# Edge sums of a graph attention layer: node numbers broadcast through DRAM, and rings of six buffers

### Which function is being tuned?

```python
h = (x_flat @ W_gat).reshape(M, HEADS, NUM_EXPERTS)          # 4 heads x 4 experts
e = leaky_relu(a_src[src] + a_dst[dst], 0.2)
ee = exp(e - e_max[dst])
denom = segment_sum(ee, dst, M)
agg = segment_sum(h[src] * (ee / (denom[dst] + 1e-16))[:, :, None], dst, M)
```

### What was edited?

The local numbers of a turn (128 x 32) are stored to DRAM and read back to all 128 partitions as one row of 4096. There each partition compares the row with its own number, which gives node x edge (`nodes`) directly. The scores are multiplied from it, and its transpose edge x node (`hot`) is what ScalarE copies from PSUM and the sums use. The rings of gathered rows and source numbers have six buffers, the others two or three. The order of work within a turn changes on PE, ScalarE and VectorE. SyncE's 192 turns are written out one by one. `D["locals"]` is a DRAM tensor of three such rows.

```diff
--- before.py
+++ after.py
...
+    DEEP = 6
...
-        got, hot, turned = three("got", [P, T, RUN, UROW]), three("hot", [P, P, N], BF16), sb("turned", [P, N, P], BF16)
-        places = sb("places", [P, P, N], BF16)
+        got = [sb(f"got{k}", [P, T, RUN, UROW]) for k in range(DEEP)]
+        lows = [sb(f"lows{k}", [P, P * N], BF16) for k in range(2)]
+        nodes, hot = [sb(f"nodes{k}", [P, P, N], BF16) for k in range(2)], three("hot", [P, N, P], BF16)
+        local = [sb(f"local{k}", [P, N], BF16) for k in range(2)]
-        msg, parts = sb("msg", [P, N, ROW]), three("parts", [P, N, 3 * ROW], BF16)
+        msg, parts = [sb(f"msg{k}", [P, N, ROW]) for k in range(2)], three("parts", [P, N, 3 * ROW], BF16)
...
         @block.sync
         def _(sp):
+            def turn(it):
+                slot = D["locals"][it % 3]
+
+                sp.wait_ge(local_ready, it + 1)
+                sp.dma_start(slot.rearrange("(e n) -> e n", n=N), local[it % 2][:, :]).then_inc(local_kept, 16)
+                at_least(sp, nodes_ready, 2 * (it - 1))
+                sp.wait_ge(local_kept, 16 * (it + 1))
+                sp.dma_start(lows[it % 2][:, :], slot.partition_broadcast(P)).then_inc(lows_in[it % 2], 16)
...
             sp.dma_start(steps[:, :], D["unit_steps"].rearrange("(p t) c -> p (t c)", p=P)).then_inc(loaded, 16)
+            for it in range(TURNS):
+                turn(it)
...
         @block.gpsimd
         def _(pool):
             def turn(it, u, k):
                 pool.wait_ge(src_ready, it + 1)
-                at_least(pool, msg_ready, it - 2)
+                at_least(pool, msg_ready, it - DEEP + 1)
                 pool.sem_inc(begun, 1)
                 for t in range(T):
                     pool.indirect_dma_start(got[u][:, t, :, :].rearrange("e k c -> e (k c)"), None, D["rows"],
...
             def scores(it, u):
                 dst = blocks_of(nc, mybir.EngineType.PE, K.dst_blocks, it * T, T)
+                pe.wait_ge(nodes_ready, 2 * (it + 1))
...
                 for t in range(T):
-                    pe.wait_ge(t_used, T * it + t + 1)
                     for r in range(RUN):
-                        ins = pe.matmul(d_view(u)[:, t * RUN + r, :], turned[:, t * RUN + r, :],
+                        ins = pe.matmul(d_view(u % 3)[:, t * RUN + r, :], nodes[u % 2][:, :, t * RUN + r],
                                         K.dst_parts[:, bass.ds(dst[t], 1), :].rearrange("p a c -> p (a c)"), start=True,
                                         stop=True)
                 ins.then_inc(d_done, 1)
+            def turn_nodes(it, u):
+                for t in range(T):
+                    at_least(pe, t_used, T * it + t - 1)
+                    for r in range(RUN):
+                        ins = pe.transpose(ps_t[t % 2][:, r, :], nodes[u % 2][:, :, t * RUN + r], K.ident_b[:, :])
+                    ins.then_inc(t_done, 1)
+
             def sums(it, u):
+                pe.wait_ge(t_used, T * (it + 1))
                 pe.wait_ge(parts_ready, it + 1)
                 at_least(pe, s_used, it - 2)
...
-                        ins = pe.matmul(ps_s[u][:, t, 0:3 * ROW], hot[u][:, :, t * RUN + r],
-                                        parts[u][:, t * RUN + r, :], start=r == 0, stop=r == RUN - 1)
+                        ins = pe.matmul(ps_s[u % 3][:, t, 0:3 * ROW], hot[u % 3][:, t * RUN + r, :],
+                                        parts[u % 3][:, t * RUN + r, :], start=r == 0, stop=r == RUN - 1)
...
             def turn(it, u, k):
                 if alive(it + 2):
-                    turn_hot(it + 2, (u + 2) % 3)
+                    scores(it + 2, u + 2)
+                    turn_nodes(it + 2, u + 2)
                 sums(it, u)
-                if alive(it + 2):
...
         @block.scalar
@@ -1261,42 +1274,46 @@
                 act.activation(src[u][:, :], K.unit_idx[:, bass.ds(it * T, T)], ACT.Copy)
                 act.drain().then_inc(src_ready, 1)
-            def turn_copy(it):
-                at_least(act, d_done, it)
-                for t in range(T):
+            def turn_copy(it, u, tiles):
+                at_least(act, s_done, it - 2)
+                for t in tiles:
                     act.wait_ge(t_done, T * it + t + 1)
-                    act.activation(turned[:, t * RUN:(t + 1) * RUN, :], ps_t[t % 2][:, :, :],
+                    act.activation(hot[u % 3][:, t * RUN:(t + 1) * RUN, :], ps_t[t % 2][:, :, :],
                                    ACT.Copy).then_inc(t_used, 1)
...
             def turn(it, u, k):
-                if alive(it + 3):
-                    act.wait_ge(gathered[u], 16 * T * (k + 1))
-                    sources(it + 3, u)
+                m, p = msg[u % 2], parts[u % 3]
+                if alive(it + 1):
+                    weigh(it + 1, u + 1)
                 act.wait_ge(msg_ready, it + 1)
                 at_least(act, s_done, it - 2)
-                act.activation(parts[u][:, :, 0:ROW], msg[:, :, :], ACT.Copy).then_inc(high_ready, 1)
+                act.activation(p[:, :, 0:ROW], m[:, :, :], ACT.Copy).then_inc(high_ready, 1)
+                if alive(it + 1):
+                    turn_copy(it + 1, u + 1, (T - 1,))
                 act.wait_ge(rest_ready, it + 1)
-                act.activation(parts[u][:, :, ROW:2 * ROW], msg[:, :, :], ACT.Copy).then_inc(mid_ready, 1)
+                act.activation(p[:, :, ROW:2 * ROW], m[:, :, :], ACT.Copy).then_inc(mid_ready, 1)
                 if alive(it + 2):
-                    turn_copy(it + 2)
-                if alive(it + 1):
-                    act.wait_ge(parts_ready, it + 1)
-                    weigh(it + 1)
+                    turn_copy(it + 2, u + 2, range(T - 1))
+                if alive(it + DEEP):
+                    act.wait_ge(gathered[u], 16 * T * (k + 1))
+                    sources(it + DEEP, u)
...
-            for it in range(3):
+            for it in range(DEEP):
...
-            def one_hot(it, u, half):
-
-                part = slice(half * N // 2, (half + 1) * N // 2)
-                dve.tensor_tensor(hot[u][:, :, part], places[:, :, part],
-                                  local[:, part].unsqueeze(1).to_broadcast([P, P, N // 2]),
-                                  ALU.is_equal).then_inc(hot_ready, 1)
+            def compare(it, u, half):
+
+                part = slice(half * P // 2, (half + 1) * P // 2)
+                at_least(dve, t_done, T * (it - 1))
+                dve.tensor_scalar(nodes[u % 2][:, part, :].rearrange("p e n -> p (e n)"),
+                                  lows[u % 2][:, half * P * N // 2:(half + 1) * P * N // 2], K.part, None,
+                                  ALU.is_equal).then_inc(nodes_ready, 1)
 
             def localise(it, u, k):
                 dve.wait_ge(gathered[u], 16 * T * (k + 1))
-                at_least(dve, s_done, it - 2)
-                dve.tensor_tensor(local[:, :].rearrange("e (t k) -> e t k", t=T), got[u][:, :, :, ROW],
-                                  K.dst_bases[:, bass.ds(it * T, T)].unsqueeze(2).to_broadcast([P, T, RUN]), ALU.subtract)
-                dve.drain()
+                at_least(dve, local_kept, 16 * (it - 1))
+                dve.tensor_tensor(local[u % 2][:, :].rearrange("e (t k) -> e t k", t=T), got[u][:, :, :, ROW],
+                                  K.dst_bases[:, bass.ds(it * T, T)].unsqueeze(2).to_broadcast([P, T, RUN]),
+                                  ALU.subtract).then_inc(local_ready, 1)
...
             def turn(it, u, k):
-                ahead, v = it + 2, (u + 2) % 3
-                rows = got[u][:, :, :, :].rearrange("e t k c -> e (t k) c")
+                rows, m, p = got[u][:, :, :, :].rearrange("e t k c -> e (t k) c"), msg[u % 2], parts[u % 3]
+                far = it + DEEP - 1
+                if alive(it + 1):
+                    messages(it + 1, u + 1)
                 dve.wait_ge(w_ready, it + 1)
-                dve.tensor_tensor(msg[:, :, HEADS:ROW].rearrange("e n (h c) -> e n h c", c=GE),
+                dve.tensor_tensor(m[:, :, HEADS:ROW].rearrange("e n (h c) -> e n h c", c=GE),
                                   rows[:, :, HEADS:ROW].rearrange("e n (h c) -> e n h c", c=GE),
-                                  msg[:, :, 0:HEADS].unsqueeze(3).to_broadcast([P, N, HEADS, GE]), ALU.mult)
+                                  m[:, :, 0:HEADS].unsqueeze(3).to_broadcast([P, N, HEADS, GE]), ALU.mult)
                 dve.drain().then_inc(msg_ready, 1)
-                if alive(ahead):
-                    localise(ahead, v, k if u == 0 else k + 1)
-                    one_hot(ahead, v, 0)
+                if alive(far):
+                    localise(far, (u + DEEP - 1) % DEEP, k if u == 0 else k + 1)
+                if alive(it + 3):
+                    dve.wait_ge(lows_in[(u + 3) % 2], 16 * lows_count(u, k))
+                    compare(it + 3, u + 3, 0)
                 dve.wait_ge(high_ready, it + 1)
```

(155 more changed lines are left out.)

### Where does the old version spend its time?

The page is one execution under the profiler, slowest core; times in us unless marked ns, Lnnn a source line. Parts: engine busy times, 40 slices in busy tenths (PEclk is TensorE's granted clock), DMA queues, the critical chain, the costliest instruction groups (busy, mean ns, idle before and its releaser), DMA issues. The chain is left out here.

```text
span 6090.8 us, 99966 instructions
## 1 busy us (share of the span) xinstructions
PE 3154.1 (52%) x32420; PEld 2700.1 (44%) x32421; DVE 4303.6 (71%) x7830; ACT 2197.0 (36%) x3874; POOL 1908.5 (31%) x1622
## 2 busy tenths in 40 slices
PE   4633691554301334347777777777446692349600
PEld 3522470343201333337676677676413482248500
DVE  7678799988826777768888888887752456753366
ACT  4644450332200000026666666666423251124300
POOL 3022000000063700025556555555200005730276
PEclk8855795776755555556656656666655695569855
DMA  4000220000114899851111111112133101158622
GB/s 118 0 25 28 78 77 11 28 28 18 40 47 129 293 305 314 305 174 40 40 41 40 40 40 41 40 40 39 19 138 110 54 1 62 50 153 267 195 75 73
DMA packets 353715, 550.31 MB, mean 90 GB/s; under 512 B 53888, under 2 KB 256950, under 8 KB 328389
## 3 DMA queue, kind: packets, MB, share of 16 engines
q1 hardware_dynamic: 167764, 364.19, 17.9%
q0 software_dynamic: 62192, 110.85, 7.5%
q10 hardware_dynamic: 123648, 73.94, 4.0%
HBM read 396.41 MB, written 149.10 MB: 90 GB/s over the span
## 5 line engine op out<-in xcount | busy, mean ns | idle before, releaser
L1201 POOL DMA_INDIRECT su_got<-unit_rows,su_src x768 | 971.6, 1265 | 1233.5 <-ACTq L1262 556.5
L1216 PE MATMUL su_ps_t<-ident_b,su_hot 128*128 128x128 bf16 x6144 | 697.5, 297 | 434.8 <-DVE su_hot L1311 302.2
L1216 PEld LDWEIGHTS su_ps_t<-ident_b,su_hot 128*128 128x128 bf16 x6144 | 593.6, 161 | 511.4 <-issue 312.9
L1268 ACT ACTIVATE su_turned<-su_ps_t 128x1024 bf16<-128x1024 bf16 x768 | 741.2, 1016 | 59.2 <-PE su_ps_t L1216 59.2
L1078 PE MATMUL ro_ps<-parts,ro_hot 128*128 x5120 | 284.6, 235 | 455.8 <-DVE ro_hot L1105 455.8
L1311 DVE TENSOR_TENSOR su_hot<-su_places,su_local 128x2048 bf16<-128x2048 bf16 x384 | 470.3, 1225 | 36.7
L1078 PEld LDWEIGHTS ro_ps<-parts,ro_hot 128*128 128x128 bf16 x5120 | 260.9, 127 | 479.7 <-issue 479.7
L818 POOL DMA_INDIRECT fi_probe<-sorted_keys,fi_chunk_idx x129 | 122.3, 948 | 1074.8 <-DVEq L903 1033.8
L1235 PE MATMUL su_ps_s<-su_parts,su_hot 128*128 128x60 bf16 x6144 | 416.8, 243 | 7.2 <-DVEq L1359 7.2
L1235 PEld LDWEIGHTS su_ps_s<-su_parts,su_hot 128*128 128x128 bf16 x6144 | 412.3, 167 | 7.4 <-DVEq L1359 7.4
L1111 DVE TENSOR_REDUCE ro_rows<-ro_ps 128x640 f32<-128x1920 f32 x160 | 344.3, 2152 | 99.4 <-DMA unit_rows<-ro_rows 98.9
(11 more groups left out here) (427 smaller groups left out, 7404.5 us busy)
## 6 DMA issues: line engine op xcount, KB each, us to landing
ro_lows<-src_low SPq DMA_DIRECT2D x160, 1024.0 KB
unit_rows<-ro_rows ACTq DMA_DIRECT2D x160, 336.0 KB
ce_w<-in_fpack SPq DMA_DIRECT2D x144, 321.0 KB, 4.2
outputs_of_four<-so_result SPq DMA_DIRECT2D x128, 256.0 KB, 2.4
we_rows<-outputs_of_four SPq DMA_DIRECT2D x32, 1024.0 KB, 4.9
ce_x<-expert_rows SPq DMA_DIRECT2D x144, 128.0 KB, 3.5
expert_results<-ce_out ACTq DMA_DIRECT2D x144, 128.0 KB, 3.8
su_got<-unit_rows,su_src POOLq DMA_INDIRECT x768
```

What stands on the lines that cost most here:

```text
L1201: pool.indirect_dma_start(got[u][:, t, :, :].rearrange("e k c -> e (k c)"), None, D["rows"], bass.IndirectOffsetOnAxis(ap=src[u][:, t:t + ...
L1216: ins = pe.transpose(ps_t[t % 2][:, r, :], hot[u][:, :, t * RUN + r], K.ident_b[:, :])
L1268: act.activation(turned[:, t * RUN:(t + 1) * RUN, :], ps_t[t % 2][:, :, :], ACT.Copy).then_inc(t_used, 1)
```

### How fast was the old version?

| what | before |
|---|---|
| time, median of 3 runs (lowest to highest) | 6080.96 us (6079.71 to 6098.24) |
| the profiled execution: its own time / span in the profile | 6092.8 us / 6090.8 us |
| busy in the whole span: PE, DVE, ACT, POOL | 3154.1, 4303.6, 2197.0, 1908.5 us |
| edge sums: first gather starts / last sums matmul | 2687.7 us / 4360.1 us, so 1672 us for 192 turns, 8.7 us a turn |
| busy in 500 us of that stage (3500 to 4000): PE, DVE, ACT, POOL | 373.85, 404.70, 323.71, 297.24 us |
| the same stretch: granted PE clock, DMA busy share | 0.61, 0.16 (40 GB/s) |

### What did the forecast say?

The prediction took a closed circle of waits in the edge sums as the bound: its terms sum to about 13.1 us a turn, 4.4 more in 186 turns, 820 us. It gave 6900 us, 6740 to 7050 in 8 cases of 10.

### What happened to the run time?

The kernel now needs 15.0% more time.

| what | before | after |
|---|---|---|
| median of 4 runs each, same chip | 6085.27 us (6079.71 to 6098.24) | 7000.88 us (6991.71 to 7015.96) |
| ratio, with its 95% interval | | 1.1504 [1.1474, 1.1533] |
| span of the profiled execution | 6090.8 us | 7002.8 us |
| edge sums, first gather to last sums matmul | 1672 us | 2686.9 to 5271.8: 2585 us |
| busy in 500 us of that stage: PE, DVE, ACT, POOL | 373.85, 404.70, 323.71, 297.24 us | 262.07, 218.50, 212.66, 146.13 us |

The account below looks back on a forecast made before the run.

Parts of the forecast that it names:

- one circle of waits: Edge sums: release, gather, landing, subtraction and copies run one after another each turn, about 13.1 us.
- VectorE's saving: Edge sums, VectorE: cheaper comparisons save about 1.2 us a turn, lost because engines idle inside the circle.
- The added 1 MB a turn by DMA: Edge sums: the added DMA traffic of 1 MB a turn has two turns of time.
- to the message subtraction: VectorE, from the base subtraction: 1.48 us, less 0.6 for the shorter comparison.
- to the first tile copy: From VectorE's message subtraction to ScalarE's first tile copy: 1.53 us.
- three copies: ScalarE's three tile copies at 0.96 us each, 2.9 us a turn.
- handovers, source copy and GpSimd's start: After the tile copies: 0.5 us for handovers and source copy, then GpSimd starts 0.7 us behind ScalarE.
- gathers: GpSimd's four gathers a turn, 0.95 us each with 0.30 between: 4.7 us.
- landing: Wait for the last gather to land, taken from the timeline before the change: 1.85 us.
- fill and end: Start and finish of the edge sums: their changes were said to about cancel.
- The other side of the forecast: Edge sums: gathers run ahead, a turn is VectorE's 6.7 us, kernel near 5700 us; faster by over 0.3% got 0.07.

### Why was the prediction right?

The forecast was 6900 us in 6740 to 7050, and 7000.88 us were measured.

The main cause, forecast and shown: the release of a gather and its use closed into one circle of waits a turn. ScalarE wrote the source numbers of turn n+6 as the last thing of its turn n. VectorE asked for gather n+6 in turn n+1, ahead of the message subtraction that lets ScalarE go on to the end of its own turn. So release, gathers, landing, subtraction, mid copy and tile copies ran one after another, 13.2 us a turn in place of 8.7. With the source numbers moved to the start of ScalarE's turn and nothing else changed, the kernel took 6012.07 us. With the base subtraction of VectorE one turn later and the source numbers left where they were, it took 5931.50 us. Either end opens the circle and gives back the whole loss. With the source numbers moved only ahead of the three tile copies it took 6461.5 us: the turn lost 2.9 us, about the length of those copies (3.09 us).

The profile named another releaser for GpSimd, the multiply of the same turn. It ended 0.7 us after the source copy. The run with the source numbers at the start of the turn, which left GpSimd's wait for a multiply as it was and took 6012.07 us, decides against it.

VectorE's saving was lost, as forecast. It was also a little smaller: two comparisons of 1.23 us became two of 0.75, 0.95 us a turn and not 1.2, since the halves took more than half of the 1.29 us of the whole size. That sits on the path only in part; the step from the base to the message subtraction took 0.80 us for 0.88 forecast.

The added 1 MB a turn by DMA does not bind, as forecast: cut to 8 KB, with DMA traffic down from 106 to 27 GB/s, the kernel took 6999.26 us.

The terms of the circle, forecast and measured in one turn: to the message subtraction 0.88 and 0.80 us; to the first tile copy 1.53 and 1.52; three copies 2.9 and 3.09; handovers, source copy and GpSimd's start 1.2 and 1.11; gathers 4.7 and 4.70; landing 1.85 and 1.93. The sum was right for most of the stage: 13.1 forecast, 13.15 there.

Two terms were too small, and they are most of the 101 us between forecast and result. The first is the turn, which was taken as the same throughout. 185 distances from one base subtraction to the next average 13.47 us ((5236.16 - 2743.38) / 185), and 0.37 us more than forecast in 186 turns is 69 us. About 45 us of them lie in the last 18 distances, which average 15.6 us, since the landing takes about 4.2 us there. The other 167 average 13.24 us, a little above the forecast, and make the rest. Two lines of those last turns in the changed kernel's timeline, the landing being 5215.51 to 5219.72:

```profile
5214.56 0.95 POOL L1217 DMA_INDIRECT su_got<-unit_rows,su_src  x1 [0.30 <-issue]
5219.72 0.22 DVE L1336 TENSOR_TENSOR su_local<-su_got,dst_bases 128x32 bf16<-128x32 f32 x1 [9.08 <-DMA su_got<-unit_rows,su_src]
```

Second, fill and end were said to cancel. From the first gather to the first multiply it now takes 42.7 us (2686.9 to 2729.6), against 20.8 us before (2687.7 to 2708.5), for five gathers are awaited there and not two.

A wait for the landing is no surprise in itself. The Trainium skill, "DMA: Bandwidth & Descriptors", section "Anatomy of one DMA — SWDGE (gpsimd) path", puts a fixed cost of about 2.0 us on a transfer that GpSimd issues and says that completion, not setup, is most of it. The trace is near that figure for most of the stage, 1.85 to 1.93 us from the end of the last issue to the first use, and not for its last turns with 4.2 us; how much of it is completion no run here shows.

The other side of the forecast, gathers that run ahead and a kernel near 5700 us, was not what this kernel does. With the circle opened by the later base subtraction the rest of the change is worth 146 us (6077.51 to 5931.50), a turn of 7.5 us and not 6.7: VectorE still waited 1.07 us a turn (70.8 us in 66 turns) for gathers that took 1124 ns on average beside its work, not 960.

### What carries over to other kernels?

The depth of a ring is not the lead it gives. Count, for one buffer, the turns from its release to its next use, and see at which point within the turn either lies: here six buffers were released at the end of a turn and asked for early in the next, which leaves less than one turn for a transfer of 6.6 us. If every engine's busy share falls while the time rises, add up one turn from a wait back to the same wait; if the pieces sum to the period, move either the release up or the use down, and the pieces that no longer lie in the circle come off the turn.

### What did the runs show of the hardware?

Gathers issued by GpSimd took longer beside some of VectorE's work: 960 ns on average in the changed kernel, where VectorE stands still while most of them are issued, 1003 and 1124 ns in the runs in which it works beside them more (source numbers ahead of the tile copies; base subtraction a turn later), 1265 ns before the change. That VectorE is busy is not enough for it. Two gathers before the change, each with the instruction of VectorE that ran when it started:

```profile
3406.21 1.23 DVE L1311 TENSOR_TENSOR su_hot<-su_places,su_local 128x2048 bf16<-128x2048 bf16 x1
3406.49 1.77 POOL L1201 DMA_INDIRECT su_got<-unit_rows,su_src  x1 [0.30 <-issue]
...
3408.29 0.56 DVE L1325 TENSOR_REDUCE su_adst<-su_ps_d 128x128 f32<-128x384 f32 x1
3408.56 0.95 POOL L1201 DMA_INDIRECT su_got<-unit_rows,su_src  x1 [0.30 <-issue]
```

Over that whole stage the 375 gathers that started during such a comparison (L1311) took 1.59 us on average, and the 188 that started during that reduction (L1325) 0.95 us. The Trainium skill, "SBUF — State Buffer", section "SBUF: two separate sides", tells of a block: while VectorE runs an instruction in a mode that takes two ports, GpSimd cannot write the descriptors of its transfers, since the two share a pair of ports. The averages agree in direction; whether the comparisons ran in such a mode no run here shows, and no run changed that instruction alone.

The landing of the gathers doubled, from 1.9 to about 4.2 us, in the last turns of the stage, with the DMA share up to 0.46 from 0.33 at fewer GB/s (91 for 106). Before the change the share rose at the end of the stage as well, 0.31 for 0.17 at 38 and 40 GB/s. With the broadcast cut to 8 KB it rose too, 0.28 for 0.11 at 23 and 27 GB/s, and the last turns were as long, 15.1 to 15.9 us, so the load of node numbers is not what did it. The cause stays open.

A weight load of 128 x 128 bf16 on PE took 104 ns (median) where the scores read their weights as contiguous rows, and 164 ns after the change, where they read every 32nd element. The sums' loads went the other way with their layout, from 167 ns (every 32nd element) to 130 ns (contiguous). Neither lay in the circle here.
